# The last routing steps of a mixture-of-experts layer and its first expert tiles put into one block

## The chip, the cores and the metric

The kernel runs on one core of a Trainium2 chip, as one launch. The metric is the device time of that launch in microseconds (us). The core has five engines that run their own instruction streams: TensorE (PE, with weight loads as PEld), VectorE (DVE), ScalarE (ACT), GpSimd (POOL) and SyncE (SP, which here only issues DMA and waits). They meet only at semaphores, and at barriers between blocks of the program.

## The reference, cut to what matters

The model takes 32 pictures and texts, makes 96 tokens of width 256 of each, and runs two layers. The change concerns the first layer's feed-forward part, `_L0_ffn_ref`:

```python
x = x + _attention(_layernorm(x, ln1_g, ln1_b), Wq, bq, ...)      # causal, 16 heads of 16
flat = _layernorm(x, ln2_g, ln2_b).reshape(-1, D)                 # 3072 tokens
top_v, top_i = jax.lax.top_k(flat @ gate_W + gate_b, 2)           # 2 of 8 experts
w = jax.nn.softmax(top_v, axis=-1)
for e in range(8):
    mid = jax.nn.gelu(flat @ exp_W1[e] + exp_b1[e])
    out = out + w_full[:, e:e + 1] * (mid @ exp_W2[e] + exp_b2[e])
```

The kernel computes an expert only for the tokens that chose it. So before the experts it has to know, for each token, which slot of an expert's list it takes, and for each tile of 128 slots which expert it belongs to.

## The kernel before, in words

The program is a chain of blocks (`nc.Block()`), with a barrier of all five engines at the end of each. Two of them matter here.

The attention block (it begins on line 939) goes over G = 8 groups of 4 sequences of 96 tokens, groups 2 to 7 in a hardware loop. It is software-pipelined: group g's attention runs beside group g-1's projection and second norm and group g-2's gate. For each group, the steps after the attention are these. DVE makes the norm's statistics (`ln_vector_stats`, `ln_vector_mean`, lines 182 and 192); POOL takes the root (`ln_pool_rstd`, lines 206 and 208); DVE makes the normed rows `zz` (`ln_vector_rows`, line 226); PE transposes them, ACT scales them, PE multiplies them by the gate's weights; DVE finds the two best experts, counts each token's rank in its expert's list, and writes the places `pos` (`gate_place`, lines 1245 and 1247). POOL then stores the token numbers at these places in DRAM, in `token_list`: eight indirect DMAs of 96 elements for each group (`scatter`, line 1354). `scatter_end` waits until all have landed and then frees `pos` for the next group. SP meanwhile stores `zz` (line 961, `norm_rows`) and the residual stream h (line 963, `stream_rows`), and loads the experts' second weights W2 over the stores that are done (line 968).

After the loop the last two groups have a tail of their own: POOL's part of it is scatter of group 6, `scatter_end`, root of group 7, the addition `ln_pool_add` (line 234), scatter of group 7, `scatter_end`.

The expert block (line 1533) begins after the barrier. DVE runs a chain of 25 small dependent instructions (lines 1667 to 1695) on the counts `total`. It gives each of the 55 tiles its expert (`tile_e`) and the place of its list (`tile_at`); each step adds one to the semaphore `routed`, and all engines wait for `ROUTE` = 25 of them. Then, for each tile, SP loads 128 token numbers of the list into `idx` (line 1545, 0.5 KB) and the expert's first weights into `W1s` (line 1554, 1 MB), with four tiles ahead; POOL gathers the 128 rows from `norm_rows` (line 1589); PE transposes them (`rows`, line 1607), multiplies by W1 (`hidden`, line 1621) and, after ACT's Gelu (line 1738), by W2 (`result`, line 1633); DVE adds the bias b2 (line 1704), and SP stores the tile. SP reads an address from SBUF with a `value_load` before each of the two loads. For the first four tiles SP issues the list and the weights in turn, with the 1 MB load of b2 after the second tile's.

## Time and profile before

| | |
|---|---|
| median of 3 runs | 1916.43 us (1913.88 to 1918.82) |
| the profiled execution | 1924.67 us, its span 1922.7 us |
| TensorE busy, mean granted clock | 85% of the span, 0.906 |
| attention block | about 562 to 998 us of the span |
| expert block | about 998 to 1424 us of the span |
| between them without matmuls | 973.7 to 1017.1 us of the span |

The profile counts an engine as busy while it executes an instruction. A "releaser" is what ended an engine's wait as semaphore events tell it. The span is that of one execution, which was 8.2 us longer than the median of the others; 2.0 us of its time lie outside its span. The granted clock is that of TensorE, as a share of 2.4 GHz; 0.50 means 1.2 GHz.

### The profile page before, as it was taken

The page shows a single profiled execution, that of the slowest core. Times are in us where ns is not written, and L with a number is a line of the kernel's source. Part 1 is how long each engine was busy: PE and PEld are TensorE (multiplying, and loading weights), DVE is VectorE, ACT ScalarE, POOL GpSimd, SP SyncE. Part 2 cuts the span into 40 slices and gives each one's busy share as a digit, 9 for nine tenths or more (in the row PEclk, how much of TensorE's full clock was granted, in tenths as well). Part 3 has the DMA queues.
Part 4 walks back from the last instruction along what each step waited for, and adds up shares of the span by engine and source line. Part 5 has one row for each costly group of instructions (what it writes and reads, how often), then busy time and mean ns, then how long its engine had stood idle before and what let it go on. Part 6 is the DMA issues. An engine that isn't in the chain of part 4 may idle for free. (4 is left out here: it accounts for less than half of the span.)

```text
span 1922.7 us, 37325 instructions
## 1 busy us (share of the span) xinstructions
PE 1628.9 (85%) x11488; PEld 1199.2 (62%) x11489; DVE 793.1 (41%) x2099; ACT 850.1 (44%) x3258; POOL 710.3 (37%) x782
## 2 busy tenths in 40 slices
PE   7479999999968887778517999999955999679999
PEld 5346666666645665556407999999953555456666
DVE  6645666666644555565420000000024666531111
ACT  1147677777728666666203444444432444211110
POOL 3545656565524355555521111111114664500000
PEclk9789999999978878887658999999986999789999
DMA  5322222222200002010116545455545110000000
GB/s 180 130 77 60 59 58 57 61 58 57 59 16 14 30 18 73 27 68 17 61 60 229 181 177 189 175 184 189 174 122 144 35 34 17 0 1 9 16 16 25
DMA packets 77437, 151.88 MB, mean 79 GB/s; under 512 B 27009, under 2 KB 60097, under 8 KB 68881
## 3 DMA queue, kind: packets, MB, share of 16 engines
q1 hardware_dynamic: 67424, 134.23, 22.2%
q0 software_dynamic: 7760, 13.54, 2.2%
q10 hardware_dynamic: 2176, 3.15, 0.4%
q8 instruction: 42, 0.69, 0.2%
q14 instruction: 35, 0.28, 0.1%
HBM read 101.42 MB, written 17.98 MB: 62 GB/s over the span
## 5 line engine op out<-in xcount | busy, mean ns | idle before, releaser
L1621 PE MATMUL bank<-arena 128*128 128x128 f32 x1760 | 207.2, 277 | 0.0
L1621 PEld LDWEIGHTS bank<-arena 128*128 128x128 f32 x1760 | 202.7, 194 | 0.1
L1633 PE MATMUL bank<-arena 128*128 x880 | 198.9, 380 | 0.0
L1407 ACT ACTIVATE arena<-bank,arena 96x96 f32<-96x96 f32 x512 | 163.8, 347 | 64.8 <-DVE arena L1165 60.4
L766 POOL TENSOR_TENSOR arena<-arena 128x384 f32<-128x384 f32 x128 | 127.1, 999 | 170.5 <-PE bank L544 102.5
L420 ACT ACTIVATE arena<-bank,arena 96x96 f32<-96x96 f32 x512 | 164.4, 336 | 55.4 <-DVE arena L411 53.8
L1704 DVE TENSOR_TENSOR arena<-bank,arena 128x256 f32<-128x256 f32 x55 | 23.3, 424 | 392.2 <-PE bank L1633 392.2
L1589 POOL DMA_INDIRECT arena<-norm_rows,arena x55 | 52.4, 953 | 356.0 <-DMA arena<-token_list 356.0
L1633 PEld LDWEIGHTS bank<-arena 128*128 128x128 f32 x880 | 163.4, 191 | 19.7
L1738 ACT ACTIVATE arena<-bank,arena 128x128 f32<-128x128 f32 x440 | 125.4, 368 | 92.0 <-PE bank L1621 92.0
L1345 POOL TENSOR_TENSOR arena<-arena 96x384 f32<-96x384 f32 x128 | 104.5, 826 | 128.6 <-DVE arena L1169 126.1
L673 DVE TENSOR_TENSOR arena<-bank,arena 128x384 f32<-128x384 f32 x256 | 129.4, 547 | 20.0 <-PE bank L516 16.2
L2308 PE MATMUL bank<-arena 128*128 (+1 forms) x384 | 127.8, 495 | 1.7 <-PEq L1991 1.7
L1035 PE MATMUL bank<-arena 96*96 96x96 f32 x512 | 75.3, 277 | 59.3 <-DVE arena L1174 42.0
L1724 ACT ACTIVATE arena<-bank,arena 128x128 f32<-128x128 f32 x110 | 44.3, 454 | 180.2 <-PE bank L1607 180.2
L411 DVE TENSOR_REDUCE arena<-bank 96x4 f32<-96x384 f32 x128 | 65.2, 549 | 126.0 <-PE bank L544 122.5
L516 PE MATMUL bank<-arena 128*128 128x384 f32 x256 | 114.2, 531 | 0.6 <-ACTq L797 0.6
L432 POOL TENSOR_TENSOR arena<-arena 96x384 f32<-96x384 f32 x128 | 105.7, 836 | 23.0 <-DVE arena L427 22.2
L1407 ACT ACTIVATION_READ_ACCUMULATOR arena<-bank,arena 96x1 f32 x512 | 109.3, 214 | 0.0
L1035 PEld LDWEIGHTS bank<-arena 96*96 96x96 f32 x512 | 53.5, 141 | 89.5 <-issue 38.5
L2308 PEld LDWEIGHTS bank<-arena 128*128 128x128 f32 x384 | 74.3, 194 | 52.7 <-issue 4.4
L420 ACT ACTIVATION_READ_ACCUMULATOR arena<-bank,arena 96x1 f32 x512 | 103.8, 203 | 0.0
(225 smaller groups left out, 3056.8 us busy)
## 6 DMA issues: line engine op xcount, KB each, us to landing
arena<-in_W1b SPq DMA_DIRECT2D x55, 1028.0 KB, 4.7
arena<-arena SPq DMA_DIRECT2D x512, 48.0 KB, 2.0
arena<-in_W SPq DMA_DIRECT2D x8, 1024.0 KB, 5.7
expert_rows<-arena SPq DMA_DIRECT2D x55, 128.0 KB, 1.7
arena<-in_patches SPq DMA_DIRECT2D x8, 768.0 KB, 4.3
arena<-arena ACTq DMA_DIRECT2D x8, 384.0 KB, 2.9
arena<-arena SPq DMA_DIRECT2D x8, 384.0 KB, 2.8
norm_rows<-arena SPq DMA_DIRECT2D x8, 384.0 KB
```

What stands on the lines that cost most here:

```text
L420: last = nc.scalar.activation(prob[:, s, b, :], rs.bank(n)[0:T, b * T:(b + 1) * T], ACT.Exp, bias=mx[:, s, b:b + 1], accum_out=sm[:, s, b: ...
L432: nc.gpsimd.tensor_tensor(prob[:, s], prob[:, s], inv[:, s, :].unsqueeze(2).broadcast_to([T, GB, T]), ALU.mult).then_inc(att_norm, 1)
L516: r_.fill(nc.tensor.matmul(r_.bank(m)[:, 0:GT], w[("wuq", "wuk")[i]][:, c * P:(c + 1) * P], (cq, ckv)[i][:], start=True, stop=True), m)
L673: ins = nc.vector.tensor_tensor(dst[:, c % 2, i, :].rearrange("p (b t) -> p b t", b=GB), src, w[table][:].unsqueeze(1).broadcast_to([P, GB ...
L766: nc.gpsimd.tensor_tensor(rot[:, c % 2, x, :], prodC[:, c % 2, x, :], swapped[:, c % 2, x, :], ALU.add).then_inc(rotated[x], 1)
L1035: last = nc.tensor.transpose(rt.bank(n)[0:T, b * T:(b + 1) * T], prob2[:, n % RING2, b, :], ident[0:T, 0:T])
L1345: nc.gpsimd.tensor_tensor(prob2[:, s], prob2[:, s], inv2[:, s, :].unsqueeze(2).broadcast_to([T, GB, T]), ALU.mult).then_inc(att_norm, 1)
L1407: last = nc.scalar.activation(prob2[:, s, b, :], rs.bank(n)[0:T, b * T:(b + 1) * T], ACT.Exp, bias=mx2[:, s, b:b + 1], accum_out=sm2[:, s, ...
L1621: last = nc.tensor.matmul(r1.bank(m)[:, j * P:(j + 1) * P], W1s[:, s % AHEAD, at:at + P], xT[:, s % 2, k, :], start=(k == 0), stop=(k == K ...
L1633: last = nc.tensor.matmul(r2.bank(s)[:, 0:D], midT[:, s % 2, k, :], W2[:, bass.ds(e, 1), k, :], start=(k == 0), stop=(k == KH - 1))
L1738: last = nc.scalar.activation(midT[:, s % 2, c, :], r1.bank(m)[:, j * P:(j + 1) * P], ACT.Gelu, bias=W1s[:, s % AHEAD, KD * HID + c:KD * H ...
L2308: last = nc.tensor.matmul(ru.bank(m)[:, 0:GT], w_[:, k, c * P:(c + 1) * P], hnT[:, k, g, :], start=(k == 0), stop=(k == KD - 1))
```

## The change

Three things change; the arithmetic stays as it was.

1. The two blocks become one. The attention block's five engine programs become functions `attend_sync`, `attend_tensor`, `attend_vector`, `attend_gpsimd` and `attend_scalar`, each called at the head of that engine's expert program. The barrier of line 940 is gone.
2. In POOL's tail, the root of group 7 stands between two halves of group 6's scatter, the addition after the second half, and `scatter_end` of group 6 after the addition.
3. The first four tiles' lists are loaded from ACT's queue, after ACT has waited for `routed`, for the last store of `zz` and for all scatters. SP issues the first tile's W1 and b2 at once when `routed` is complete, then waits for the first two lists, then issues the other three W1.

```diff
-        block = nc.Block()
-        with block:
-            @block.sync
-            def _(sp):
+        def attend_sync(sp):
...
-                scatter(G - 2, range(GB))
-                scatter_end(G - 2)
-                ln_pool_rstd(pool, norm_index(G - 1), twice=False)
-                ln_pool_add(pool, True, G - 1, norm_index(G - 1))
-                scatter(G - 1, range(GB))
-                scatter_end(G - 1)
+            scatter(G - 2, range(2))
+            ln_pool_rstd(pool, norm_index(G - 1), twice=False)
+            scatter(G - 2, range(2, GB))
+            ln_pool_add(pool, True, G - 1, norm_index(G - 1))
+            scatter_end(G - 2)
+            scatter(G - 1, range(GB))
+            scatter_end(G - 1)
...
             @block.sync
             def _(sp):
+                attend_sync(sp)
                 sp.wait_ge(routed, ROUTE)
...
                 for s in range(AHEAD):
-                    load_idx(0, s)
                     load_w1(0, s)
-                    if s == 1:
+                    if s == 0:
                         sp.dma_start(b2, a["b2"]).then_inc(b2_loaded, 16)
+                        for n in range(2):
+                            sp.wait_ge(idx_loaded[n], 16)
...
             @block.scalar
             def _(act):
+                attend_scalar(act)
...
+                def first_idx(s):
+                    at = act.value_load(tile_at[0:1, s:s + 1], min_val=0, max_val=LIST - P)
+                    act.dma_start(idx[:, s:s + 1], list_d[bass.ds(at, P), :]).then_inc(idx_loaded[s], 16)
+
+                act.wait_ge(routed, ROUTE)
+                act.wait_ge(zz_stored, 16 * G + 1)
+                act.wait_ge(scattered, 16 * TOPK * GB * G)
+                for s in range(AHEAD):
+                    first_idx(s)
                 rows_out(0, 0)
                 rows_out(0, 1)
```

The first place to look at is POOL's stream, from the end of the loop to the first gathers. `token_list` is written by the scatters, L206 and L208 are the root, L234 is the addition. Before:

```order
L1354 DMA token_list<-arena 31616x1 [waits pos_ready]
L1354 DMA token_list<-arena 31616x1 x7
L206 TENSOR_TENSOR arena<-arena 96x4 [waits scattered,ln_row,ln_mean]
L208 TENSOR_TENSOR arena<-arena 96x4 [waits ln_chain]
L234 TENSOR_TENSOR arena<-arena 96x1024 [waits ln_row]
L1354 DMA token_list<-arena 31616x1 [waits pos_ready]
L1354 DMA token_list<-arena 31616x1 x7
L940 UNCONDITIONAL_BRANCH [waits scattered]
L1582 UNCONDITIONAL_BRANCH [waits barrier_Pool_Activation_PE_DVE_SP_gather]
L1589 DMA arena<-norm_rows,arena 128x256 [waits idx_loaded0]
```

And in the changed kernel:

```order
L1348 DMA token_list<-arena 31616x1 [waits pos_ready]
L1348 DMA token_list<-arena 31616x1 x3
L206 TENSOR_TENSOR arena<-arena 96x4 [waits ln_row,ln_mean]
L208 TENSOR_TENSOR arena<-arena 96x4 [waits ln_chain]
L1348 DMA token_list<-arena 31616x1 x4
L234 TENSOR_TENSOR arena<-arena 96x1024 [waits ln_row]
L1348 DMA token_list<-arena 31616x1 [waits scattered,pos_ready]
L1348 DMA token_list<-arena 31616x1 x7
L1586 DMA arena<-norm_rows,arena 128x256 [waits scattered,idx_loaded0]
L1586 DMA arena<-norm_rows,arena 128x256 [waits idx_loaded1]
```

The root no longer waits for `scattered`, and the first gather follows the last scatter on POOL with no barrier between them.

The second place is SP's stream from the last W2 load to its first loads for the experts. L1545 is a list and L1554 (L1549 in the changed kernel) a W1. Before:

```order
L968 DMA arena<-in_W 128x2048 [waits h_stored]
L968 DMA arena<-in_W 128x2048
L940 UNCONDITIONAL_BRANCH [waits h_stored,zz_stored]
L1535 UNCONDITIONAL_BRANCH [waits barrier_Pool_Activation_PE_DVE_SP_release]
L1544 TENSOR_LOAD arena [waits routed]
L1544 ISA x2
L1545 REGISTER_ALU
L1545 DMA arena<-token_list 128x1
L1553 TENSOR_LOAD arena
```

And in the changed kernel, where L1560 loads b2:

```order
L965 DMA arena<-in_W 128x2048 [waits h_stored]
L965 DMA arena<-in_W 128x2048
L1548 TENSOR_LOAD arena [waits routed,h_stored,zz_stored]
L1548 ISA x2
L1549 ISA
L1549 DMA arena<-in_W1b 128x2056
L1560 DMA arena<-in_b 128x2048
L1548 TENSOR_LOAD arena [waits idx_loaded1,idx_loaded0]
L1548 ISA x2
L1549 ISA
L1549 DMA arena<-in_W1b 128x2056
```

The lists have left this stream, and one W1 and b2 stand ahead of the wait for them.

The third place is DVE's stream at the old boundary. L1247 (L1242) is the last step of `gate_place`, L1667 (L1666) the first of the tile layout. Before:

```order
L1245 SCALAR_TENSOR_TENSOR arena<-arena 96x8 [waits places_free,gate_chain]
L1247 COPY arena<-arena 96x4 [waits gate_chain]
L940 UNCONDITIONAL_BRANCH [waits gate_chain]
L1655 UNCONDITIONAL_BRANCH [waits barrier_Pool_Activation_PE_DVE_SP_release]
L1667 TENSOR_SCALAR arena<-arena 96x8
```

And in the changed kernel:

```order
L1240 SCALAR_TENSOR_TENSOR arena<-arena 96x8 [waits places_free,gate_chain]
L1242 COPY arena<-arena 96x4 [waits gate_chain]
L1666 TENSOR_SCALAR arena<-arena 96x8 [waits gate_chain]
L1667 CAST arena<-arena 96x8 [waits routed]
```

The tile layout now waits for nothing but the instruction ahead of it on the same engine.

## Rows read from the trace of the kernel before

**Rows 1.** Busy time by stretch: us, then each engine's, PEclk, DMA share, GB/s.

```profile
1010.00:1020.00 10.00, 0.66 (x2) 0.29 (x2) 0.00 (x0) 0.81 (x2) 1.95 (x2) 0.50 0.98 362
1040.00:1380.00 340.00, 340.00 (x2349) 318.59 (x2348) 19.95 (x47) 145.06 (x470) 44.40 (x47) 1.00 0.51 181
```

**Rows 2.** Who waited for whom, 943 to 1030 us: total, times, longest.

```profile
PE bank L1607 <- DMA arena<-norm_rows,arena: 46.4, 2, 43.4
...
DVE arena L1667 <- PEq L940: 21.5, 1, 21.5
```

**Rows 3.** POOL at the barriers of two blocks: ns, first and last start.

```profile
L940 POOLq DRAIN  x1: 5283/5283/5283, 992.2 to 992.2; - x1
...
L491 POOLq DRAIN  x1: 55/55/55, 559.2 to 559.2; - x1
```

**Rows 4.** POOL in order of time: start, us, what, idle before it.

```profile
955.99 0.92 POOL L1354 DMA_INDIRECT token_list<-arena  x1 [0.30 <-issue]
962.38 0.20 POOL L206 TENSOR_TENSOR arena<-arena 96x4 f32<-96x4 f32 x1 [5.47 <-DMA token_list<-arena]
...
965.32 2.35 POOL L234 TENSOR_TENSOR arena<-arena 96x1024 f32<-96x1024 f32 x1 [1.55 <-DVE arena L226]
...
977.15 0.97 POOL L1354 DMA_INDIRECT token_list<-arena  x1 [9.49 <-DVEq L1248]
...
985.76 0.92 POOL L1354 DMA_INDIRECT token_list<-arena  x1 [0.30 <-issue]
```

**Rows 5.** DVE in order of time.

```profile
952.77 0.38 DVE L192 BATCH_NORM_AGGREGATE arena<-arena 96x2 f32<-96x6 f32 x4 [0.17 <-DVE arena L182]
963.86 1.38 DVE L226 TENSOR_SCALAR arena<-arena 96x256 f32<-96x256 f32 x4 [10.71 <-issue]
...
976.07 0.17 DVE L1247 COPY arena<-arena 96x4 int32<-96x4 int32 x1
...
997.78 0.17 DVE L1667 TENSOR_SCALAR arena<-arena 96x8 f32<-96x8 f32 x1 [21.54 <-PEq L940]
...
1006.27 0.06 DVE L1695 MEMSET arena<- 128x4 f32 x1
```

**Rows 6.** SP's DMA issues in order of time.

```profile
970.72 0.84 SPq L968 DMA_DIRECT2D arena<-in_W  x2
...
1007.35 0.36 SPq L1545 DMA_DIRECT2D arena<-token_list  x1
```

**Rows 7.** POOL and PE in order of time: gathers, transposes, first hidden product.

```profile
1010.18 0.99 POOL L1589 DMA_INDIRECT arena<-norm_rows,arena  x1 [23.50 <-DMA arena<-token_list]
...
1014.70 0.96 POOL L1589 DMA_INDIRECT arena<-norm_rows,arena  x1 [3.53 <-DMA arena<-token_list]
...
1020.80 0.69 PE L1607 MATMUL bank<-arena 128*128 128x128 f32 x2 [3.02 <-DMA arena<-norm_rows,arena]
...
1021.28 5.38 PE L1621 MATMUL bank<-arena 128*128 128x128 f32 x32
```

**Rows 8.** Issue to landing of the lists (L1545), then of the gathers (L1589).

```profile
DMA to landing us min/median/max: 2.0/2.0/8.4
...
DMA to landing us min/median/max: 2.7/3.5/6.8
```

**Rows 9.** POOL and DVE inside the attention loop, in order of time.

```profile
683.73 0.22 POOL L206 TENSOR_TENSOR arena<-arena 96x4 f32<-96x4 f32 x1
...
927.43 1.38 DVE L226 TENSOR_SCALAR arena<-arena 96x256 f32 x4
...
927.61 1.09 POOL L1354 DMA_INDIRECT token_list<-arena  x1 [0.18 <-issue]
```

**Rows 10.** All scatters (L1354): ns min/median/max, first and last start.

```profile
L1354 POOL DMA_INDIRECT token_list<-arena x64: 915/920/1161, 677.4 to 985.8; - x64
```

**Rows 11.** POOL's waits, 640 to 992 us: total, times, longest.

```profile
POOL arena L234 <- DMA token_list<-arena: 36.7, 6, 7.1
```

**Rows 12.** DMA queues: packets, MB, share of 16 engines.

```profile
q8 instruction: 42, 0.69, 0.2%
```

More of the change, by code:

```diff
@@ new lines, in attend_sync, with next_slab, after, load_w2 @@
+        def attend_sync(sp):
+            sp.dma_start(slab, hnT[:, :, 0, :]).then_inc(slab_loaded, 16)
+            for n in c2:
+                sp.dma_start(c2[n], a[n]).then_inc(w2_loaded, 16)
+            sp.dma_start(ids, a["ids"]).then_inc(w2_loaded, 16)
+            sp.dma_start(iota8, a["iota8"]).then_inc(w2_loaded, 16)
+            sp.dma_start(iota_t, a["iota_t"]).then_inc(w2_loaded, 16)
+            sp.wait_ge(t2, 1)
+            sp.dma_start(list_d.rearrange("(p n) o -> p (n o)", p=P), zeros_i.bitcast(I32)).then_inc(
+                list_zero, 16)
+            def next_slab(g):
+                rp.wait_filled(sp, g, V1)
+                sp.dma_start(slab, hnT[:, :, g + 1, :]).then_inc(slab_loaded, 16)
+            def after(g):
+                sp.wait_ge(ln_row, norm_index(g) + 1)
+                sp.dma_start(rows_d.rearrange("(g b p) d -> g p b d", b=GB, p=T)[g], zz[:]).then_inc(zz_stored, 16)
+                sp.wait_ge(ln_added, norm_index(g) + 1)
+                sp.dma_start(h_d[g], h[:, g].rearrange("p b d -> p (b d)")).then_inc(h_stored, 16)
+            def load_w2(e, stored):
+                sp.wait_ge(h_stored, 16 * stored)
+                for e_ in (e, E // 2 + e):
+                    sp.dma_start(W2[:, e_], a["W2"][:, e_]).then_inc(w2_early, 16)
+            sp.sem_inc(zz_stored, 1)
+            next_slab(0)
+            for g in range(1, G):
+                if g < G - 1:
+                    next_slab(g)
+                after(g - 1)
+                if g >= 3 and g % 2:
+                    load_w2((g - 3) // 2, g)
+            after(G - 1)
+            load_w2(G // 2 - 1, G)
+            sp.wait_ge(zz_stored, 16 * G + 1)
+            sp.wait_ge(h_stored, 16 * G)
@@ L1562, in _ @@
                 for s in range(AHEAD):
-                    load_idx(0, s)
                     load_w1(0, s)
-                    if s == 1:
+                    if s == 0:
                         sp.dma_start(b2, a["b2"]).then_inc(b2_loaded, 16)
+                        for n in range(2):
+                            sp.wait_ge(idx_loaded[n], 16)
                 with sp.Fori(0, QUADS - 2) as i:
@@ L1583, in _ @@
             def _(pool):
+                attend_gpsimd(pool)
                 def gather(i, s):
@@ L1602, in _ @@
             def _(pe):
+                attend_tensor(pe)
                 def rows(i, s):
@@ L1656, in _ @@
             def _(v):
+                attend_vector(v)
                 vec = nc.vector
```

903 lines of the change are left out of this document (433 added, 470 removed).

## The prediction

> **What bounds the kernel now.** I read the stretches first, then the waits around the block boundary, and then the engines in order of time. Inside the experts nothing can absorb a shift: from 1040 to 1380 us TensorE is busy 340.00 of 340 us at the full granted clock, with the DMA at half load [rows 1]. So whatever moves the first `hidden` product earlier moves the whole rest by as much. Before that product TensorE does next to nothing: in 943 to 1030 us its longest wait is 43.4 us, for the first gathered rows [rows 2]. That wait is the end of one serial chain, and the change works on this chain alone. It begins when the last group's statistics are complete, at 952.77 + 0.38 = 953.15 [rows 5], and ends at the first `hidden` at 1021.28 [rows 7], 68.1 us later. Its links are:
>
> - wait of the root for group 6's scatters to land, 953.15 to 962.38: 9.2 (POOL is idle for the last 5.47 of it) [rows 4, 5];
> - root, until DVE's rows start at 963.86: 1.5 [rows 4, 5];
> - rows, transposes, gate, rank and place, to the end of L1247 at 976.24: 12.4 [rows 5];
> - to the first scatter at 977.15: 0.9, then eight issues to 985.76 + 0.92 = 986.68: 9.5 [rows 4];
> - landing: POOL's next instruction, the DRAIN, begins at 992.2: 5.5 [rows 3, 4];
> - the barrier: POOL's DRAIN takes 5.28, and DVE goes on at 997.78: 5.6 [rows 3, 5]. DVE had been waiting for 21.5 us [rows 2];
> - tile layout, 997.78 to 1006.33: 8.55 [rows 5];
> - address and issue of the first list, at 1007.35: 1.0 [rows 5, 6]; to the first gather at 1010.18: 2.8 [rows 6, 7];
> - to the second gather at 1014.70: 4.5; to its transposes at 1020.80: 6.1; to `hidden`: 0.5 [rows 7]. `hidden(0, 0)` stands behind the transposes of tile 1, so the second gather counts.
>
> The sum is 68.1. Both slow gathers ran while the DMA was 98% busy with W1 and b2 [rows 1].
>
> **The change, part by part.**
>
> *Root between the halves.* Four scatters are out before 953.15 (the eighth starts at 955.99 and they come every 1.22), so POOL is free when the statistics are. The root follows at about 953.35 in place of 962.38. That an indirect DMA in front costs the root nothing is seen in the loop, where L206 starts with no idle time at 683.73 behind a scatter [rows 9]. The 9.2 becomes 0.2: gain 9.0. The second half is then issued from about 955 to 959.7, the addition takes 2.35 [rows 4] to about 962.1, and group 6's last scatter, issued at 958.6, lands 6 to 7 later, at about 965. The last step of `gate_place`, at 976.07 before [rows 5], moves to 967.0 and needs that landing just before, so it isn't late, with 1 to 2 us to spare. The addition now lies beside the transposes and ACT's scaling of the same group; I count it at nothing, and if DVE's gate work had to wait for it the whole of it would cost 2.35. h is stored after the addition, so the last W2 are loaded some 5.5 us before the old 970.72 [rows 6]; nobody waits for them, and they are through when the scatters' second half begins.
>
> *One block.* The barrier and the DRAIN (5.6) go from the chain, and the layout (8.55) runs from about 967.4 to 976 beside the eight scatters, which last to 977.6. Their landing is the later event, so the layout's cover is the issue and the landing together (9.5 + 5.5, against 8.55: 6.5 to spare). Gain 14.1. What the layout may cost is its effect on POOL, which issues meanwhile. The nearest rows are in the loop: L1354 beside DVE's 1.38 us of rows took 1.09, where one takes 0.92 [rows 4, 9], so 0.17 for 1.4 us of DVE. The layout is 8.55 long, which makes 1.0 at that rate; the ends are 0 and 8.55 (every scatter held until the layout is over). I take 0.3, since 48 of the 64 scatters are issued in the loop beside DVE's work, and their median is still 0.920 [rows 10].
>
> *Landing.* After the last issue it took 5.5 with the DMA idle; in the loop the same wait was 36.7 / 6 = 6.1 on average and 7.1 at most [rows 11]. Now W1 and b2 of the first tile, 2 MB issued at about 977, move at the same time. I take 6.5 in place of 5.5: loss 1.0, ends 0 and 1.6 beyond what the row of before had.
>
> *First lists.* ACT reads the address after the landing: 1.0 as on SP, then 2.8 to the first gather, the same as before [rows 6, 7], since a list lands in 2.0 when nothing else moves [rows 8] and the 2 MB are through by then. The second list is now 1.1 behind the first in place of 2.3 and isn't behind a W1, so the second gather follows the first by 1.2 to 1.8; I take 1.5 in place of 4.5: gain 3.0. ACT has nothing else to do in this time, so its four loads keep nobody.
>
> *Second gather.* It lands in 2.7 to 6.8 [rows 8]; before, 6.1. SP issues the second W1 when the second list has landed, about when this gather starts, so the load overlaps only the gather's end. I take 5.0 (ends 3.5 and 6.1): gain 1.1. The second W1 is then issued some 11 us before `hidden(0, 1)` asks for it (5 to the transposes, 0.5, and 5.38 for the first tile [rows 7]).
>
> Sum: 9.0 + 14.1 - 0.3 - 1.0 + 3.0 + 1.1 = 25.9 us. With all good ends it is 9.0 + 14.1 + 3.3 + 2.6 = 29, with all bad ends (apart from a full hold of the scatters) 9.0 + 14.1 - 1.0 - 1.6 + 2.7 + 0 = 23. The profiled execution would go from 1924.67 to about 1898.8. It was 8.2 above the median of the three runs, for reasons outside this chain, so I take the gain off the median: 1916.43 - 25.9 = 1890.5.
>
> **A rule that speaks against the overlap.** A scatter beside DVE was stretched by 0.17 us [rows 9]. The Trainium skill (SBUF — State Buffer, "SBUF: two separate sides") says that GpSimd builds the descriptors of its DMAs through a port pair that VectorE holds alone during some of its instructions, so that such a DMA waits until VectorE is done. By that rule the scatters could be held for most of the layout; by the row they lose about a tenth of it. The row is of this kernel and of the same instruction, and I go by it.
>
> **A rule on the queue.** The same skill (DMA: Bandwidth & Descriptors, "Issuing engines are not separate DMA queues") says that loads issued by ScalarE run on the same 16 DMA engines as SP's, and save issue time alone. By it the lists gain from their place ahead of three W1, not from the queue's name; my sum has the same terms by either view.
>
> **The rivals.**
>
> - *The layout holds the scatters* (chance 0.07). DVE's instructions keep POOL from building its DMAs, and the scatters end 8.55 later at worst. Gain 25.9 + 0.3 - 8.55 = 17.7, time 1898.7. For it: the stretched 1.09. Against it: it was 0.17 only.
> - *The 5.28 us come back* (0.05). If the DRAIN is work that POOL owes after indirect DMAs, the first gather pays it. For it: the block that ends at L491, where POOL had issued none, has a DRAIN of 55 ns [rows 3]. Against it: L206 at 683.73 follows a scatter at once [rows 9]. Gain 20.6, time 1895.8.
> - *Not felt* (0.02). The first tiles come earlier but wait later, for W1 or a gather. From 1040 us on there is no idle TensorE time to find [rows 1], and all loads ahead are issued relative to the first tile. Time 1911 to 1922.
> - *Slower* (0.03). The code of the loops comes to lie elsewhere, and an engine has to load part of a loop's code anew in each pass. One kind of code load shows 42 packets in the whole run [rows 12], too few for that now. The eight groups and about 13 passes of four tiles would each have to lose over 25.9 / 21 = 1.2 us before it decides; with 2 us it ends at 1890.5 + 42 = 1932.
> - My forecast has the remaining 0.83.
>
> **How the numbers follow.** The forecast's own range is 1887.5 to 1893.5 from the ends, and 1885 to 1896 with the 2.5 us by which the runs differ. The first two rivals reach 1898.7; I let the range go to 1898, and leave out the top of the first, the third and the fourth, and a little of the forecast at either side. 0.3% is 5.7 us, about what a measurement of this kernel tells from no change. All of the first two rivals and the forecast are beyond it: faster 0.95, same 0.02, slower 0.03.
>
> **What would show it.** In the changed profile the root should start about 0.2 us behind the statistics, no DRAIN of POOL should stand between the last scatter and the first gather, and the layout should be over before the last scatter's issue is. The eight scatters should come every 1.22 to 1.3 us. From the last of them to the first `hidden` it should be about 6.5 + 1.0 + 2.8 + 1.5 + 5.0 + 0.5 = 17.3 us, where it was 34.6, and the wait for the first gathered rows should be 25 us shorter. The prediction is wrong if scatters come every 2 us, if a list or the second gather takes over 8 us because of W1 and b2, or if the two loops' passes change their length.

## The result, and the profile after

Median of 16 runs 1906.22 us, against 1920.62 us (16 runs) for the kernel before on the same chips: ratio 0.992, 95% interval 0.9901 to 0.9939. The gain is real but about 15 us, not the 25.9 forecast, and the time lies above the range. The profiled execution has a span of 1903.6 us, where the one before had 1922.7: 19.1 us less.

First the link that the change was made for, and the one that failed. This is the timeline of the changed kernel, POOL, SP's and ACT's issues and DVE's end of the layout (start, us, what, idle before it). L1348 is the scatter, L965 the last two W2, L1549 is W1, L1560 is b2, L1744 the first lists, L1586 the gather. "Landing" is used throughout for the time from the end of the last scatter's issue to its completion.

```profile
950.52 0.38 DVE L192 BATCH_NORM_AGGREGATE arena<-arena 96x2 f32<-96x6 f32 x4 [0.17 <-DVE arena L182]
950.98 0.20 POOL L206 TENSOR_TENSOR arena<-arena 96x4 f32<-96x4 f32 x1 [0.99 <-DVE arena L192]
...
952.45 1.48 DVE L226 TENSOR_SCALAR arena<-arena 96x256 f32<-96x256 f32 x4 [1.56 <-issue]
...
964.76 0.17 DVE L1242 COPY arena<-arena 96x4 int32<-96x4 int32 x1
965.07 0.17 DVE L1666 TENSOR_SCALAR arena<-arena 96x8 f32<-96x8 f32 x1
965.74 0.84 SPq L965 DMA_DIRECT2D arena<-in_W  x2
965.83 0.92 POOL L1348 DMA_INDIRECT token_list<-arena  x1 [6.25 <-DVEq L1243]
...
970.74 1.35 POOL L1348 DMA_INDIRECT token_list<-arena  x1 [0.30 <-issue]
...
973.62 0.06 DVE L1694 MEMSET arena<- 128x4 f32 x1
974.79 0.36 SPq L1549 DMA_DIRECT2D arena<-in_W1b  x1
974.84 0.92 POOL L1348 DMA_INDIRECT token_list<-arena  x1 [0.30 <-issue]
975.20 0.42 SPq L1560 DMA_DIRECT2D arena<-in_b  x1
991.55 3.51 ACTq L1744 DMA_DIRECT2D arena<-token_list  x4
994.42 0.99 POOL L1586 DMA_INDIRECT arena<-norm_rows,arena  x1 [18.66 <-DMA arena<-token_list]
995.43 2.60 SPq L1549 DMA_DIRECT2D arena<-in_W1b  x3
995.71 0.96 POOL L1586 DMA_INDIRECT arena<-norm_rows,arena  x1 [0.30 <-DMA arena<-token_list]
...
1001.72 0.69 PE L1605 MATMUL bank<-arena 128*128 128x128 f32 x2 [3.72 <-DMA arena<-norm_rows,arena]
1002.20 1.06 PE L1619 MATMUL bank<-arena 128*128 128x128 f32 x4
```

The root stands right behind the statistics (in [rows 4] it waited 5.47 us). The layout starts 0.14 us behind the last place copy and ends at 973.68, before the last scatter is issued (in [rows 5] it began 21.54 us after DVE went idle). There is no DRAIN. But between the last scatter's end, 975.76, and ACT's first list, 991.55, nothing runs on any engine for 15.8 us; [rows 3, 4] have 5.5 us from the last scatter to the landing. What was going on then is seen in the changed kernel's busy time by stretch (us; PE, PEld, DVE, ACT, POOL; PEclk; DMA share; GB/s):

```profile
965.00:974.80 9.80, 0.00 (x0) 0.00 (x0) 7.72 (x28) 0.00 (x0) 6.88 (x7) 0.50 0.69 208
974.80:980.00 5.20, 0.00 (x0) 0.00 (x0) 0.00 (x0) 0.00 (x0) 0.92 (x1) 0.50 0.88 48
980.00:985.00 5.00, 0.00 (x0) 0.00 (x0) 0.00 (x0) 0.00 (x0) 0.00 (x0) 0.50 0.76 120
985.00:990.50 5.50, 0.00 (x0) 0.00 (x0) 0.00 (x0) 0.00 (x0) 0.00 (x0) 0.50 0.64 236
```

The DMA engines are 88% busy right behind the last scatter and move 48 GB/s, where later they are 64% busy and move 236. This is the time in which the 2 MB of W1 and b2 are in flight beside the last scatter. SP's queue by itself shows it, from 974 to 982 and then from 982 to 991 us (packets, MB, share of the time of 16 engines):

```profile
q1 hardware_dynamic: 56, 0.40, 82.3%
...
q1 hardware_dynamic: 249, 1.79, 59.7%
```

That is 1.9 us on average for each of the first 56 packets and 0.35 for the others. The trace's records of single packets show where the last scatter was. Between 976.4 and 985.7 no packet of any scatter moved. The last scatter's packets ran from 985.7 to 986.7, and its completion came at 990.5. So they started 9.9 us behind the end of its issue, where in the kernel before they started 0.6 behind it: all of the 9.4 us that the landing grew by lies ahead of their start. The loads suffer as well: issue to landing of W1 (55 of them), of b2, and of the first lists in the changed kernel, one answer of the trace behind the other:

```profile
L1549 SPq DMA_DIRECT2D arena<-in_W1b x55: 345/346/364, 974.8 to 1372.6; - x55
...
DMA to landing us min/median/max: 4.4/4.7/11.6
...
L1560 SPq DMA_DIRECT2D arena<-in_b x1: 421/421/421, 975.2 to 975.2; - x1
...
DMA to landing us min/median/max: 16.5/16.5/16.5
...
L1744 ACTq DMA_DIRECT2D arena<-token_list x4: 352/352/379, 991.6 to 994.7; - x4
...
DMA to landing us min/median/max: 2.0/2.0/2.2
```

A W1 takes 4.7 us at the median; the one beside the scatters took 11.6 us, b2 of the same size 16.5. The lists, with nothing beside them, took the 2.0 of [rows 8]. And from 1020 to 1360 us TensorE has no idle time, as in [rows 1]:

```profile
1020.00:1360.00 340.00, 340.00 (x2349) 318.35 (x2348) 19.96 (x47) 144.85 (x470) 44.22 (x47) 1.00 0.51 181
```

From the first `hidden` to the end it is 901.4 us (before 901.5). So the whole 19.1 us came ahead of that product: the chain from the last statistics to it is 51.3 us where it was 68.1 (16.8), and the statistics themselves came 2.2 us earlier (950.90 against 953.15), which lies ahead of all that was changed and differs by more than that between profiles (938.8 to 955.7 us in the runs below).

The chain in each profiled run (one profile each), in us behind the last statistics. The column "landing" is when the last scatter's completion came, in brackets how long after the last issue ended. The last column is from the first `hidden` to the end.

| run | place done | last issue ends | landing | first list | gathers 1, 2 | transposes of tile 1 | first hidden | rest |
|---|---|---|---|---|---|---|---|---|
| before | 23.1 | 33.5 | 39.0 (5.4) | 54.2 | 57.0, 61.6 | 67.7 | 68.1 | 901.5 |
| after | 14.0 | 24.9 | 39.6 (14.8) | 40.7 | 43.5, 44.8 | 50.8 | 51.3 | 901.4 |
| e1 | 14.4 | 24.8 | 32.4 (7.7) | 47.7 | 50.5, 54.8 | 60.9 | 61.3 | 901.5 |
| e2 | 15.8 | 26.7 | 42.0 (15.3) | 43.0 | 45.9, 47.2 | 52.7 | 53.2 | 901.5 |
| e3 | 14.5 | 25.4 | 32.9 (7.6) | 33.9 | 36.8, 38.1 | 43.9 | 44.4 | 907.4 |
| e5 | 14.2 | 25.0 | 32.2 (7.1) | 33.2 | 36.1, 37.4 | 43.5 | 44.0 | 900.7 |
| e6 | 14.0 | 24.9 | 34.6 (9.8) | 35.7 | 38.5, 39.8 | 45.9 | 46.4 | 906.1 |
| e7 | 15.0 | 25.9 | 31.2 (5.4) | 32.2 | 35.6, 36.9 | 42.9 | 43.3 | 908.9 |
| e8 | 14.0 | 24.9 | 39.4 (14.6) | 40.5 | 43.3, 44.6 | 47.5 | 48.0 | 901.1 |
| e9 | 14.0 | 24.9 | 38.1 (13.2) | 39.1 | 41.9, 43.2 | 48.6 | 49.1 | 900.3 |
| e10 | 16.3 | 27.2 | 40.6 (13.4) | 41.7 | 45.2, 46.5 | 49.3 | 49.8 | 898.9 |
| e11 | 23.2 | 34.1 | 39.4 (5.3) | 40.5 | 43.8, 47.8 | 53.8 | 54.3 | 901.4 |
| e12 | 22.9 | 33.4 | 38.7 (5.4) | 53.9 | 58.3, 63.4 | 68.6 | 69.1 | 907.2 |
| e13 | 14.2 | 25.0 | 32.4 (7.3) | 33.4 | 36.2, 37.5 | 43.6 | 44.1 | 908.6 |

### The profile page after: what moved, and what is told of

It is laid out like the page before. It is cut to its first block and busy times, and to the rows that moved or that the text cites. A ratio compares the mean times of both kernels' runs of the same rounds, so it can differ in the third digit from the quotient of the medians.

```text
span 1903.6 us, 37317 instructions
## 1 busy us (share of the span) xinstructions
PE 1637.2 (86%) x11488; PEld 1206.9 (63%) x11489; DVE 801.2 (42%) x2099; ACT 850.6 (45%) x3258; POOL 711.1 (37%) x782
## 3 DMA queue, kind: packets, MB, share of 16 engines
q1 hardware_dynamic: 66848, 134.23, 22.9%
## 5 line engine op out<-in xcount | busy, mean ns | idle before, releaser
L1586 POOL DMA_INDIRECT arena<-norm_rows,arena x55 | 52.4, 953 | 347.1 <-DMA arena<-token_list 338.2
L432 POOL TENSOR_TENSOR arena<-arena 96x384 f32<-96x384 f32 x128 | 105.8, 837 | 23.1 <-DVE arena L427 22.2
```

The source lines that it names most:

```text
L432: nc.gpsimd.tensor_tensor(prob[:, s], prob[:, s], inv[:, s, :].unsqueeze(2).broadcast_to([T, GB, T]), ALU.mult).then_inc(att_norm, 1)
```

## The experiments

The theory at this point: the large loads beside the last scatters hold back the scatters' completion, and the wait that went from the barrier came back there. Its rivals: the landing is long because the layout on DVE delayed POOL's descriptors; or the last two W2, issued at 965.74, do it. A run with these two W2 left out (e4) gave no time; e3 and e7 separate them instead.

**e1: the root alone.** The kernel before, with the root between the half scatters and nothing else.

```
-                scatter(G - 2, range(GB))
-                scatter_end(G - 2)
+                scatter(G - 2, range(2))
                 ln_pool_rstd(pool, norm_index(G - 1), twice=False)
+                scatter(G - 2, range(2, GB))
                 ln_pool_add(pool, True, G - 1, norm_index(G - 1))
+                scatter_end(G - 2)
```

> The kernel before with one part of the change: POOL's root of the last group between the halves of the scatter before it, the addition and the end of that scatter behind. The barrier and the order of the first lists stay. Both theories agree here: the wait of 10.7 us ahead of DVE's last rows shrinks to 1.6, and the time falls by 9 us (ratio 0.995). If it falls by less than 5 us, the part isn't additive with the rest and the account of the 16.8 us by links is wrong.

Measured: 1922.42 us against 1923.68, ratio 0.9987 (0.9958 to 1.0016). In the profile the root's term is right: place is done at 14.4 instead of 23.1. But the first `hidden` is only 6.8 us earlier: the W2 loads now run beside the scatters, the landing takes 7.7 instead of 5.4, and the barrier and everything behind it stand as before. Over the runs the part is not measurable: the forecast 9 us did not come, and by the expectation's own test (less than 5) the part does not simply add to the others.

**e2: b2 behind all W1.** 1 MB beside the last scatters instead of 2.

```
                     load_w1(0, s)
                     if s == 0:
-                        sp.dma_start(b2, a["b2"]).then_inc(b2_loaded, 16)
                         for n in range(2):
                             sp.wait_ge(idx_loaded[n], 16)
+                sp.dma_start(b2, a["b2"]).then_inc(b2_loaded, 16)
```

> The changed kernel, but SP loads b2 behind the four first-tile weights; only the first 1 MB weight load still runs beside the last scatters. Theory A (the last scatters land 14.8 us after their last issue because W1 and b2 are loaded beside them): half the bytes are gone, so the landing takes 8 to 11 us and the first hidden product comes 4 to 7 us earlier. Theory B (the landing is late because the last W2 loads and the tile layout ran beside the scatters' issue): the landing stays at 14 to 15 us and nothing moves by more than 1 us.

Measured: 1906.87 us, ratio 0.9916 (0.9878 to 0.9954). The landing took 15.3 us, as long as with 2 MB. That is the number of theory B, not of theory A, so this run alone would speak for the W2 and the layout; e3 decides between them. If the loads do it, the delay isn't proportional to their bytes. The place step also waited 1.47 us here for group 6's last scatter, though nothing ahead of it differs from the changed kernel, where it didn't wait: its slack is small and varies from one execution to another.

**e3: no large load beside the landing.** SP waits for the first two lists before the first W1.

```
+                for n in range(2):
+                    sp.wait_ge(idx_loaded[n], 16)
                 for s in range(AHEAD):
                     load_w1(0, s)
-                    if s == 0:
-                        sp.dma_start(b2, a["b2"]).then_inc(b2_loaded, 16)
-                        for n in range(2):
-                            sp.wait_ge(idx_loaded[n], 16)
+                sp.dma_start(b2, a["b2"]).then_inc(b2_loaded, 16)
```

> The changed kernel, but SP waits for the first two lists before it loads any expert weights, and b2 comes behind the weights; nothing large runs beside the landing. Theory A: landing 5.5 to 6.5 us, as in the kernel before, so the lists are out 8 to 9 us earlier; the first weight load is then issued 5 us behind the landing and needs about 5 to 7, so that the first hidden product comes about 11 us behind the landing, as now, and the whole is 8 us faster than the changed kernel (ratio to before about 0.988). Theory B: the landing stays at 14 to 15 us and the weights are late on top: not faster than the changed kernel.

Measured: 1905.62 us, ratio 0.9897 (0.9846 to 0.9948). The timeline of this run, where L1348 is the last scatter, L1743 the first lists, L1585 the gather, L1549 the first W1:

```profile
976.14 0.92 POOL L1348 DMA_INDIRECT token_list<-arena  x1 [0.30 <-issue]
985.64 3.52 ACTq L1743 DMA_DIRECT2D arena<-token_list  x4
988.49 0.99 POOL L1585 DMA_INDIRECT arena<-norm_rows,arena  x1 [11.43 <-DMA arena<-token_list]
989.78 0.97 POOL L1585 DMA_INDIRECT arena<-norm_rows,arena  x1 [0.30 <-issue]
989.82 3.72 SPq L1549 DMA_DIRECT2D arena<-in_W1b  x4
```

and its busy time behind the last issue:

```profile
977.00:983.50 6.50, 0.00 (x0) 0.00 (x0) 0.00 (x0) 0.00 (x0) 0.05 (x1) 0.50 0.03 9
```

The lists come 8.6 us behind the last scatter's end, not 15.8, and the first `hidden` at 44.4, 6.9 us earlier than after. The layout lies beside the scatters here too, and the last two W2 are issued at the same point, so neither is what made 14.8 of 7.6. What differs is W1 and b2 beside the landing: that settles the cause of these 7.2 us, and theory B falls. The ratio is only 0.0023 better than after's and its interval takes after's in: this profile loses 6.0 us again behind the first `hidden`, 1.2 of them in that product itself and 4.8 in the last stage (see the last section). The product does not wait for a W1; its 32 matmuls (L1618 here) take longer without a gap:

```profile
996.04 6.32 PE L1618 MATMUL bank<-arena 128*128 128x128 f32 x32
```

In the changed kernel they take 5.16. The granted clock rose from 1.2 to 2.4 GHz 5.4 us behind the product's start here and 3.0 behind it there.

**e5 and e6: a quarter of a MB beside the scatters, in rows of 2 KB or of 8 KB.** e3 with a part of b2 ahead of the wait for the lists.

```
+                sp.dma_start(b2[:, 0:2], a["b2"][:, 0:2]).then_inc(b2_loaded, 16)     # e5
+                sp.dma_start(b2[0:32], a["b2"][0:32]).then_inc(b2_loaded, 16)         # e6
                 for n in range(2):
                     sp.wait_ge(idx_loaded[n], 16)
                 for s in range(AHEAD):
                     load_w1(0, s)
-                sp.dma_start(b2, a["b2"]).then_inc(b2_loaded, 16)
+                sp.dma_start(b2[:, 2:E], a["b2"][:, 2:E]).then_inc(b2_loaded, 16)     # e5
+                sp.dma_start(b2[32:P], a["b2"][32:P]).then_inc(b2_loaded, 16)         # e6
...
```

> Loads behind the first two lists, as in the run before, but one quarter of b2 (0.25 MB, rows of 2 KB on 128 partitions) is issued where the first W1 and b2 stood, beside the last scatters. The landing was 7.6 us with nothing there, 15.3 with 1 MB and 14.8 with 2 MB. Theory A1 (bytes share the DMA engines): a quarter of a MB costs 1 to 2 us, landing 8 to 9.5. Theory A2 (each large packet of an engine waits its turn between the scatters' packets, and they for it, so packets count and not bytes): the same number of packets as 1 MB, landing 13 to 15.

> The same with a quarter of b2 that is 32 partitions of 8 KB: 0.25 MB again, but a quarter of the packets. A1: landing 8 to 9.5, as its twin. A2: about a quarter of the way, 9 to 10.5, and clearly below its twin.

Measured, one execution each: 1891.79 and 1893.54 us. Landing 7.1 us with rows of 2 KB, 9.8 with rows of 8 KB, against 7.6 with nothing. As a pair they fit neither theory: A1 has 8 to 9.5 for both, and A2 has e6 well below e5, where it is above. The same 0.25 MB costs nothing in one form and some 2.2 us (over e3) in the other, by one profile each. The small part itself lands late in both; this is issue to landing in e5 and then in e6:

```profile
DMA to landing us min/median/max: 6.9/6.9/6.9
```

```profile
DMA to landing us min/median/max: 9.0/9.0/9.0
```

**e7: the last W2 moved too.** b2 with group 7's W2, the last two W2 behind the lists and two W1; nothing large is issued from the second half scatter to the landing.

```
+                    if g == G - 1:
+                        sp.dma_start(b2, a["b2"]).then_inc(b2_loaded, 16)
             after(G - 1)
-            load_w2(G // 2 - 1, G)
...
+                for n in range(2):
+                    sp.wait_ge(idx_loaded[n], 16)
                 for s in range(AHEAD):
                     load_w1(0, s)
-                    if s == 0:
-                        sp.dma_start(b2, a["b2"]).then_inc(b2_loaded, 16)
-                        for n in range(2):
-                            sp.wait_ge(idx_loaded[n], 16)
+                    if s == 1:
+                        load_w2(sp, G // 2 - 1, G)
```

> Nothing large runs beside the last eight scatters: b2 is loaded with the W2 of group 7's turn, the last two W2 behind the first two lists and two W1. Landing 5.5 to 6 us behind the last issue if W2 was what was left of the delay (7.6 against 5.4 in the kernel before), 7.6 if not. First hidden product 42 to 43 us behind the last statistics (51.3 in the changed kernel, 68.1 before), and no wait later for b2; 8 us faster than the changed kernel, ratio to before about 0.988. Against it: the result of the first tile may wait for the last W2, 1 to 3 us.

Measured: 1903.63 us against 1921.28, ratio 0.9894 (0.9852 to 0.9937). The landing is 5.4 us, that of before. With e3 this splits the 14.8: 5.4 by itself, 2.2 for the last W2 ahead of it, 7.2 for W1 and b2. But the W2 are now missed: behind the first `hidden` TensorE is idle for 1.92 us until they have landed.

**e8: W1 held behind the gathers.** After, with the last three W1 behind the first two gathers instead of behind the lists.

```
                         for n in range(2):
-                            sp.wait_ge(idx_loaded[n], 16)
+                            sp.wait_ge(gathered[n], 16)
```

> The changed kernel, but SP issues the second to fourth W1 when the first two gathers have landed, not when the first two lists have. If these loads are what stretches the second gather (6.0 us to its transposes, 3.5 is the median of all), its transposes come 3.5 to 4 us behind its issue and the first hidden product 2 to 2.5 us earlier, at 49 us behind the statistics; if it is the four gathers that hold each other, it stays at 6. The second hidden product may then wait 0 to 1 us for its W1.

Measured, one execution: 1894.34 us. The first half is after's (landing 14.6). The second gather's transposes (L1605) stand 2.9 us behind its issue instead of 6.0: the three W1 beside it cost 3.1 us.

```profile
987.67 0.96 POOL L1586 DMA_INDIRECT arena<-norm_rows,arena  x1 [0.30 <-DMA arena<-token_list]
...
990.53 0.69 PE L1605 MATMUL bank<-arena 128*128 128x128 f32 x2 [0.59 <-DMA arena<-norm_rows,arena]
```

**e9: the first W1 in four pieces.** Rows of 2 KB, as the harmless ones of e5, but the full 1 MB.

```
-                for s in range(AHEAD):
+                e0 = sp.value_load(tile_e[0:1, 0:1], min_val=0, max_val=E - 1)
+                for c in range(4):
+                    cols = slice(c * W1_ROW // 4, (c + 1) * W1_ROW // 4)
+                    sp.dma_start(W1s[:, 0, cols], a["W1b"][:, bass.ds(e0, 1), cols].rearrange("p o n -> p (o n)")
+                                 ).then_inc(w1_first, 16)
+                for n in range(2):
+                    sp.wait_ge(idx_loaded[n], 16)
+                for s in range(1, AHEAD):
                     load_w1(0, s)
...
+                sp.dma_start(b2, a["b2"]).then_inc(b2_loaded, 16)
```

> As the run with b2 last (1 MB of W1 beside the last scatters, landing 15.3 us), but the first tile's W1 comes as four loads of 2056-byte rows in place of one of 8224-byte rows: the same bytes in four times as many, four times smaller pieces. Theory A3 (a scatter's small writes wait behind large pieces; a quarter MB in 2 KB pieces cost nothing, in 8 KB pieces 2.2 us): landing 7 to 9 us and first hidden product 44 to 46 us behind the last statistics. Theory A1 (the bytes count): landing 13 to 15 us as there, hidden at 51 to 53.

Measured: 1901.57 us against 1919.5, ratio 0.991 (0.988 to 0.994). Landing 13.2: 2.1 us less than e2's 15.3 with the same MB in rows of 8 KB. Theory A3's 7 to 9 did not come: small rows do not free the scatters, and 1 MB of them costs where 0.25 MB (e5) did not.

**e10: pieces and held loads together.** b2 with group 7's W2, the last W2 in eight pieces, the first W1 in four as in e9, and the other W1 behind two gathers as in e8.

```
+                    if g == G - 1:
+                        sp.dma_start(b2, a["b2"]).then_inc(b2_loaded, 16)
...
+            for e_ in (E // 2 - 1, E - 1):
+                for k in range(0, KH, 2):
+                    sp.dma_start(W2[:, e_, k:k + 2], a["W2"][:, e_, k:k + 2]).then_inc(w2_early, 16)
```

> All that the runs pointed to: b2 loaded with the W2 of group 7's turn, the last two W2 and the first W1 in pieces of 2 KB where they stood, the other three W1 held until two gathers have landed. By A3: landing 5.5 to 7.5, lists and gathers as in the changed kernel, second gather to transposes 2.9, first hidden product at 39 to 41.5 (51.3 in the changed kernel): 10 to 12 us faster than it, ratio to before about 0.986. By A1: landing 13 to 15, hidden at 47 to 49, 3 us faster than the changed kernel.

Measured: 1897.93 us against 1919.5, ratio 0.9882 (0.986 to 0.9904), the lowest with e13's. The held W1 give their 3 us (transposes 2.8 behind the gather); the landing stays at 13.4 against a forecast of 5.5 to 7.5, and place is 2.3 us late: DVE waits 1.96 us for group 6's last scatter. That b2, now loaded beside that scatter, does this is not shown, since the same wait was 1.47 us in e2, where b2 comes last.

**e11: one block alone.** After, but with POOL's tail of before (no root between the halves), no lists from ACT, and SP loading lists and W1 in the old order once all scatters have landed.

```
-                scatter(G - 2, range(2))
+                scatter(G - 2, range(GB))
+                scatter_end(G - 2)
                 ln_pool_rstd(pool, norm_index(G - 1), twice=False)
-                scatter(G - 2, range(2, GB))
...
+                sp.wait_ge(scattered, 16 * TOPK * GB * G)
                 for s in range(AHEAD):
+                    load_idx(0, s)
                     load_w1(0, s)
```

> One part alone: one block, but POOL's tail as before, and SP loads the first lists in the order of before, after a wait for all scatters; no W1 or b2 can run beside them. The barrier's 5.6 and the layout's 8.55 us go: first hidden product at 54 to 55 us behind the last statistics (68.1 before), landing 5.4 as before since W2 is through when the last scatters are issued. Ratio 0.993. A rival: the 5.28 us of POOL's DRAIN come back ahead of its first gather, hidden at 59.

Measured: 1901.63 us against 1919.5, ratio 0.9905 (0.9875 to 0.9936). With one of the three parts it is as fast as the changed kernel (L1539 is a list, L1548 a W1, L1585 the gather):

```profile
976.64 0.92 POOL L1348 DMA_INDIRECT token_list<-arena  x1 [0.30 <-issue]
984.00 0.36 SPq L1539 DMA_DIRECT2D arena<-token_list  x1
985.17 0.36 SPq L1548 DMA_DIRECT2D arena<-in_W1b  x1
...
987.33 0.99 POOL L1585 DMA_INDIRECT arena<-norm_rows,arena  x1 [9.77 <-DMA arena<-token_list]
...
991.33 0.96 POOL L1585 DMA_INDIRECT arena<-norm_rows,arena  x1 [3.01 <-DMA arena<-token_list]
```

The landing takes 5.3, the list goes out at once and its gather follows. From the last statistics to the first `hidden` it gains 13.8 us, where the block's term was forecast at 14.1: this term is right when no load is beside the landing. After has the root's 9 us on top of this and gives them back in the landing.

**e12: the lists alone.** The kernel before, with ACT's first lists and SP's new order.

```
                 for s in range(AHEAD):
-                    load_idx(0, s)
                     load_w1(0, s)
-                    if s == 1:
+                    if s == 0:
                         sp.dma_start(b2, a["b2"]).then_inc(b2_loaded, 16)
+                        for n in range(2):
+                            sp.wait_ge(idx_loaded[n], 16)
...
+                for s in range(AHEAD):
+                    first_idx(s)
```

> The other part alone: two blocks with their barrier and POOL's tail as before, but the first lists on ACT's queue, the first W1 and b2 issued ahead and the others behind two lists. The scatters have landed long before. If W1 and b2 ahead of the lists do no harm of their own, hidden comes 3 us earlier, at 65; if a list that is issued beside the two large loads takes 5 to 8 us in place of 2.0, it comes no earlier or up to 5 us later.

Measured, one execution: 1925.03 us. The first `hidden` is at 69.1, not earlier than before's 68.1. ACT's lists and SP's W1 go out in the same microsecond, and the small loads are slow beside the large ones (L1745 are the lists, L1554 is W1, L1565 b2, L1590 the gather):

```profile
1000.64 3.56 ACTq L1745 DMA_DIRECT2D arena<-token_list  x4
1000.73 0.37 SPq L1554 DMA_DIRECT2D arena<-in_W1b  x1
1001.15 0.42 SPq L1565 DMA_DIRECT2D arena<-in_b  x1
1005.05 0.99 POOL L1590 DMA_INDIRECT arena<-norm_rows,arena  x1 [24.95 <-DMA arena<-token_list]
...
1010.09 0.96 POOL L1590 DMA_INDIRECT arena<-norm_rows,arena  x1 [4.05 <-DMA arena<-token_list]
```

A list takes 4.4 us to its gather instead of 2.8, and the second gather follows after 5.0. The other queue bought nothing here, though the DMA engines were only 55% busy from 1000.00 to 1005.05.

**e13: e3 and e8 in one.** No large load beside the landing, and of the W1 only the first before the two gathers have landed.

```
+                for n in range(2):
+                    sp.wait_ge(idx_loaded[n], 16)
                 for s in range(AHEAD):
                     load_w1(0, s)
                     if s == 0:
-                        sp.dma_start(b2, a["b2"]).then_inc(b2_loaded, 16)
                         for n in range(2):
-                            sp.wait_ge(idx_loaded[n], 16)
+                            sp.wait_ge(gathered[n], 16)
+                    if s == 1:
+                        sp.dma_start(b2, a["b2"]).then_inc(b2_loaded, 16)
```

> The changed kernel with no large load beside the last scatters' second half (SP waits for the first two lists before the first W1), and the next W1 and b2 only when the first two gathers have landed. Both places where the changed kernel lost time are mended together. From e3: landing of the last scatters 7.6 us behind the last issue, lists at 33.9 us behind the statistics. From e8: second gather to its transposes 2.9 us or less where e3 had 4.6. Theory (large transfers beside small DMAs cost in both places, and independently): first hidden product at 42 to 43 us behind the statistics, where the changed kernel has 51.3 and e3 44.4; ratio to the kernel before 0.992 - 8.5/1920 = 0.9875. Rival 1 (the two gains are one and the same): first hidden at 44.4 as in e3. Rival 2 (loads that come later are missed): b2 is issued behind two W1 at about 42 us and the second and third tile wait for W1; hidden comes at 43 but TensorE waits over 3 us between the first tiles, and the ratio is 0.990 or above.

Measured: 1906.03 us against 1927.41, ratio 0.9882 (0.9839 to 0.9924). The first `hidden` is at 44.1, as in e3 (44.4), not at 42 to 43; that is rival 1's number. (The expectation's 4.6 for e3's second gather was a misreading: its transposes stand 5.8 behind it.) The reason is in the timeline: the second gather and the one W1 start together, and that one is enough.

```profile
987.52 0.96 POOL L1589 DMA_INDIRECT arena<-norm_rows,arena  x1 [0.30 <-issue]
987.57 7.21 SPq L1549 DMA_DIRECT2D arena<-in_W1b  x2
...
993.65 0.69 PE L1608 MATMUL bank<-arena 128*128 128x128 f32 x2 [3.83 <-DMA arena<-norm_rows,arena]
```

Gather to transposes is 6.1 with one W1 beside it, 6.0 with three (after), 2.9 with none (e8). As at the landing (15.3 with 1 MB, 14.8 with 2), the first MB does the damage and more added nothing. e10 and e13 beat both kernels by their ratio; that either is better than after is likely and not shown, since the intervals overlap.

## Why the prediction was wrong

*What bounds the kernel: right.* The chain of the last statistics to the first `hidden` sets the time, and the rest moved with it unchanged (901.5 and 901.4 us).

*Root between the halves: right.* The wait of 9.2 us is 0.1. Group 6's last scatter landed 1.0 us before the place step asked for it, as worked out, but that is less than it varies by: in e1, e2, e3, e7, e10 and e13 DVE waited 0.2 to 2.0 us for it. Place was done at 14.0, forecast 0.2 + 1.5 + 12.4 = 14.1.

*One block: right.* Barrier and DRAIN are gone, the layout is hidden (14.2 to 22.8, the last issue ends at 24.9). Of the eight scatters one was stretched to 1.35 us, the eight cost 0.4 more than before, forecast 0.3 of 0 to 8.55. So the rival *the layout holds the scatters* falls. The rule of the Trainium skill (SBUF — State Buffer, "SBUF: two separate sides") had 8.55 us at stake; 7.7 us of DVE work beside the scatters show 0.4. The rival *the 5.28 us come back* falls too: the first gather starts 2.9 us behind its list's issue, and the next 1.29 behind it.

*Landing: this is the step that failed.* The prediction took 6.5 in place of 5.5, a loss of 1.0 with ends 0 and 1.6. It took 14.8, so the term is 8.3 short, of 9.1 that are missing in the chain (25.9 forecast, 16.8 found). Its far end was taken from [rows 11], the landing in the attention loop, with what happens to run there. Nothing large is issued there in the same microsecond as a group's last scatter, and the bound did not cover that. A row that should have warned stood in the same table: in [rows 1] and [rows 8] gathers beside W1 and b2 took 6.8 us and a list 8.4, where alone they took 2.7 and 2.0. The prediction used these rows for the gathers and not for the scatters. e3 (7.6) against the changed kernel shows the cause of 7.2 us. e7 (5.4) against e3 shows that the last W2 are the other 2.2, and here a second statement failed: that the W2 come 5.5 us earlier and "are through when the scatters' second half begins". Behind the statistics they were issued at 14.8 where it was 17.6 before, 2.7 us earlier, and at 965.74 beside the first scatter at 965.83, so that they ran beside the scatters.

*First lists: right.* 1.0 and 2.8 to the first gather, the second 1.3 behind it (forecast 1.5). But "the 2 MB are through by then" was true only because the landing waited for about as long. e12's one profile shows what the part is worth alone: nothing. This agrees with the Trainium skill (DMA: Bandwidth & Descriptors, "Issuing engines are not separate DMA queues"), by which DMAs of all engines run on the same 16 DMA engines: from ACT's queue a list took 4.4 us to its gather beside SP's loads.

*Second gather: 6.0 instead of 5.0*, within its ends. SP issued three W1 at 995.43, before this gather at 995.71, not towards its end. e8 prices them at 3.1 us.

Then 25.9 - 8.3 - 1.0 + 0.2 = 16.8 us for the chain, as measured. The medians' difference, 14.4 to 15.4 us, is 1 to 2 less; that is within the interval (0.9901 to 0.9939, 11.7 to 19.0 us).

*One of the signs was badly worked out.* The prediction has "the wait for the first gathered rows should be 25 us shorter", and it fell from 43.4 to 35.0 us. That wait begins behind the gate's matmuls, which the root moves 9 us forward as well, so that even the whole forecast would have shortened it by some 17 us only.

*What stays open.* Why large loads and scatters hold each other up so much is not shown. The bytes alone don't say it: 0.25 MB cost 0 or 2.2 us by the length of their rows, 1 MB 5.6 (e9 against e3) or 7.7, 2 MB 7.2. e5 and e6 go with a cost that grows with the length of a row, e9 against a rule by that length alone. The Trainium skill (DMA: Bandwidth & Descriptors, "Queues, rings and completion order") says that each DMA engine takes the queues in turn and drains a whole packet of one before it goes on; large packets would then hold small ones up, as e5 and e6 have it. It also says ("Latency and other measured facts") that an access to HBM takes longer when the load on it is high, and that this is most of a transfer's fixed cost. No run here separates the two. Taking turns does not say by itself why the large packets were slow too: 1.9 us each while the scatter stood, 0.35 later.

## What to carry to other kernels

Before a load is moved up into a wait, look at what the wait is for. If it is the completion of small scattered writes, or a small list or gather on the critical path, a large load beside it can double or nearly treble it (5.4 to 14.8 us here), and the first MB did that in both places. Put large loads behind the small transfers that the chain needs (e3), or check that they are through before (e7), and price such a neighbour with the slowest row of any small transfer beside a large one, not with the average. Then ask what the loads were early for: e7 moved two W2 too far back and pays 1.9 us of the gain for it. In e3 TensorE waits for none of the loads that were moved.

## What the runs showed of the hardware

**Small transfers beside large ones.** Landing of a list 2.0 us alone, its gather 2.8 behind the issue; 4.4 beside 2 MB (e12). Gather to transposes 2.9 alone, 6.0 to 6.1 beside one W1 or three. Last scatter to landing 5.4 alone, 13.2 to 15.3 beside 1 or 2 MB. W1 4.7 alone, 11.6 beside scatters.

**POOL's DRAIN.** At the barrier behind indirect DMAs it took 5.28 us [rows 3]. Without a barrier nothing in its place was found (first gather 2.9 us behind its list's issue).

**Small transfers, packet by packet.** With no load beside them the last scatter's packets were through 0.7 us behind the end of its issue, and the completion came 4.7 us later (before). So most of a quiet landing is not spent on the packets themselves.

**TensorE's clock at the first product.** It was at 1.2 GHz when the first `hidden` started in every profile, and rose 2.3 to 5.4 us behind the start. The product took 4.83 to 6.32 us, the longer the later it rose. So two profiles can differ by 1.5 us here with the same work.

**TensorE's clock in the last stage.** Five profiles (e3, e6, e7, e12, e13) have 906 to 909 us behind the first `hidden`, the others 899 to 901.5. In e3 the granted clock falls to its lower level (1.2 GHz) again and again. Busy time by stretch in e3:

```profile
1530.00:1537.00 7.00, 5.46 (x24) 3.22 (x23) 6.18 (x16) 5.83 (x10) 4.20 (x3) 1.00 0.00 0
1537.00:1540.40 3.40, 3.40 (x9) 2.27 (x10) 3.04 (x5) 0.00 (x0) 2.92 (x4) 0.55 0.00 0
```

and in the changed kernel:

```profile
1530.00:1537.00 7.00, 7.00 (x29) 4.19 (x28) 6.02 (x14) 5.73 (x9) 1.09 (x2) 1.00 0.10 30
1537.00:1540.40 3.40, 2.73 (x13) 1.57 (x12) 2.79 (x10) 3.11 (x5) 2.89 (x2) 1.00 0.00 0
```

In e3 TensorE had been idle for 1.5 of the 7 us ahead of the fall, in short gaps. The falls return in each pass, which takes 27.3 us there and 25.6 in the changed kernel, and the stage loses 4.8 us in all; in the changed kernel the clock stayed at its higher level through this stretch, with gaps of its own. One profile of each kernel doesn't tell whether the change in the loads' order brings the falls or the chance of the moment, and this stays open. So single executions (e5, e6, e8, e12) are read here by their chain and not by their time.
